# Selective scan: all steps that prepare the next chunk, but the projection, one state further back

### Which function is being tuned?

```python
x_dbl = jnp.einsum('bkdl,kcd->bkcl', xs, x_proj_w)
dts, Bs, Cs = jnp.split(x_dbl, [DT_RANK, DT_RANK + D_STATE], axis=2)
dts = jnp.einsum('bkrl,kdr->bkdl', dts, dt_w)
...
delta = jax.nn.softplus(dts + dt_bias[None, :, :, None])
...
def step(h, inp):
    d_t, x_t, B_t, C_t = inp
    dA = jnp.exp(d_t[..., None] * As)
    h = dA * h + (d_t * x_t)[..., None] * B_t[:, :, None, :]
    y = jnp.einsum('bkdn,bkn->bkd', h, C_t)
    return (h, y)
```

### What was edited?

`prepare` is the function of each engine that is called after state n. All its steps but the projection (n == 0 on TensorE) are called one state later: the copies of the rows of B and C and of the delta rows in state 2 instead of 1, the two delta products in 3 instead of 2, ScalarE's functions in 4 to 7 instead of 3 to 6, VectorE's in 8 to 10 instead of 7 to 9, and GpSimd's u in 11 instead of 10.

```diff
@@ -359,7 +359,7 @@
                             mm = pe.matmul(ps_p[0:104, 0, :], xproj[:, k, half, :], piece(xc, k, c, half),
                                            start=(half == 0), stop=(half == 1))
                         mm.then_inc(xd_ready, 1)
-                    if n == 2:
+                    if n == 3:
                         pe.wait_ge(dts_ready, t + (1 + LAST))
                         pe.matmul(ps_p[:, 0, :], dtw[96:104, k, 0:P], rest[96:104, :],
                                   start=True, stop=True).then_inc(dt_ready, 1)
@@ -421,7 +421,7 @@
                 act.sem_inc(delta_ready, LAST)
 
                 def prepare(n, k, c, t, s):
-                    if n == 1:
+                    if n == 2:
                         act.wait_ge(xd_ready, t + 1)
                         if not isinstance(t, int) or t >= 2:
                             act.wait_ge(rows_stored, 16 * t - 16)
@@ -429,28 +429,28 @@
                         act.activation(rows[s][:, :], ps_p[0:32, 0, :], ACT.Copy).then_inc(rows_ready, 1)
                         act.activation(rest[96:104, :], ps_p[96:104, 0, :], ACT.Copy).then_inc(dts_ready, 1)
 
-                    if n in (3, 4):
-                        half = n - 3
+                    if n in (4, 5):
+                        half = n - 4
                         act.wait_ge(dt_ready, 2 * t + (half + 1))
-                        if n == 3 and (not isinstance(t, int) or t >= 2):
+                        if n == 4 and (not isinstance(t, int) or t >= 2):
 
                             act.wait_ge(dbx_ready, t * ND + (FREE - ND))
                             act.wait_ge(pool_dbx_ready, t * NP - NP)
-                        if n == 3:
+                        if n == 4:
 
                             act.wait_ge(delta_ready, t + 1)
                         act.activation(u[s][:, half, :], ps_p[:, half, :], ACT.Abs,
                                        bias=wa("dt_b", 2 * k + half)).then_inc(abs_ready, 1)
                         act.activation(relu[:, half, :], ps_p[:, half, :], ACT.Relu,
                                        bias=wa("dt_b", 2 * k + half)).then_inc(relu_ready, 1)
-                    if n == 5:
+                    if n == 6:
                         act.wait_ge(abs_ready, 2 * t + 2)
                         act.wait_ge(relu_ready, 2 * t + 2)
                         act.activation(ps_p[:, :, :], u[s][:, :, :], ACT.Exp, scale=-1.0).then_inc(e_ready, 1)
-                    if n == 6:
+                    if n == 7:
                         act.wait_ge(e_ready, t + 1)
                         act.activation(delta[s][:, :, :], ps_p[:, :, :], ACT.Ln, bias=1.0).then_inc(ln_ready, 1)
-                    if n == 6:
+                    if n == 7:
                         act.activation(poly[:, :, :], ps_p[:, :, :], ACT.Square, scale=3.0 ** -0.5,
                                        bias=sq_bias[:, :]).then_inc(sq_ready, 1)
 
@@ -507,19 +507,19 @@
                 dve.sem_inc(state_saved, NS)
 
                 def prepare(n, k, c, t, s):
-                    if n == 7:
+                    if n == 8:
                         dve.wait_ge(ln_ready, t + 1)
                         dve.wait_ge(sq_ready, t + 1)
                         dve.scalar_tensor_tensor(delta[s][:, :, :], ps_p[:, :, :], 0.02, delta[s][:, :, :],
                                                  ALU.is_lt, ALU.add).then_inc(far_ready, 1)
                         dve.scalar_tensor_tensor(ps_p[:, :, :], poly[:, :, :], 13.0 / 16.0, ps_p[:, :, :],
                                                  ALU.add, ALU.mult).then_inc(near_ready, 1)
-                    if n == 8:
+                    if n == 9:
                         dve.wait_ge(far_ready, t + 1)
                         dve.wait_ge(near_ready, t + 1)
                         dve.tensor_tensor(ps_p[:, :, :], ps_p[:, :, :], delta[s][:, :, :],
                                           ALU.min).then_inc(log_ready, 1)
-                    if n == 9:
+                    if n == 10:
                         dve.wait_ge(log_ready, t + 1)
                         dve.wait_ge(relu_ready, 2 * t + 2)
                         dve.tensor_tensor(delta[s][:, :, :], ps_p[:, :, :], relu[:, :, :],
@@ -570,7 +570,7 @@
                 pool.memset(state[:, :, :, :], 0.0).then_inc(state_reset, 1)
 
                 def prepare(n, k, c, t, s):
-                    if n == 10:
+                    if n == 11:
                         pool.wait_ge(delta_ready, t + (1 + LAST))
                         pool.tensor_tensor(grid(u[s][:, :, :]), grid(delta[s][:, :, :]), piece(xc, k, c),
                                            ALU.mult).then_inc(u_ready, 1)
```

### Where does the old version spend its time?

How to read it: one execution, slowest core, us unless ns; L and a number is a source line. 1 busy time by engine, 2 the same in 40 slices (tenths; PEclk the granted TensorE clock), 3 DMA queues, 4 the chain that set the end, 5 groups by cost and what they waited for, 6 DMA issues and landing times. The chain is left out here.

```text
span 9059.5 us, 101563 instructions
## 1 busy us (share of the span) xinstructions
PE 7527.1 (83%) x27968; PEld 3670.6 (41%) x27968; DVE 6771.7 (75%) x8611; ACT 5199.8 (57%) x6470; POOL 3447.1 (38%) x1486
## 2 busy tenths in 40 slices
PE   6989989998889988997649999999666777777767
PEld 2322323223232333322327999998232223323243
DVE  1999999993799999996665665564777777777756
ACT  1555555552455555553334555553788999999931
POOL 0999999991699999993000000000000000000000
PEclk9998999999898999998879999998999988999879
DMA  1232233220232233320012333322000000000000
GB/s 42 101 105 98 98 103 106 101 96 1 81 107 101 97 107 109 103 96 30 0 53 44 53 52 52 52 53 69 1 0 0 1 0 1 0 1 1 1 1 17
DMA packets 223696, 483.29 MB, mean 53 GB/s; under 512 B 21784, under 2 KB 95768, under 8 KB 221600
## 3 DMA queue, kind: packets, MB, share of 16 engines
q1 hardware_dynamic: 223424, 480.13, 18.1%
HBM read 461.17 MB, written 18.87 MB: 53 GB/s over the span
## 5 line engine op out<-in xcount | busy, mean ns | idle before, releaser
L562 DVE TENSOR_TENSOR_SCAN h_b<-ps_da_b,state_b,dbx_b 128x512 f32<-128x512 f32 x2048 | 2501.8, 1273 | 181.7 <-ACT ps_da_b L473 136.5
L598 POOL TENSOR_TENSOR h_b<-h_b,c_all_b 128x1024 f32<-128x1024 f32 x1024 | 2397.2, 2357 | 224.9 <-ACT state_b L460 220.1
L390 PE MATMUL ps_y_b<-h_b,common_sb 128*128 128x512 f32 x4096 | 2198.7, 665 | 270.2 <-POOL h_b L598 255.6
L473 ACT ACTIVATE ps_da_b<-delta_b,neg_a_b 128x512 f32<-128x512 f32 x2048 | 1403.7, 691 | 1428.6 <-DVE h_b L562 1411.8
L390 PEld LDWEIGHTS ps_y_b<-h_b,common_sb 128*128 128x128 f32 x4096 | 764.0, 203 | 1661.4 <-issue 964.7
L1951 DVE TENSOR_SCALAR u_tok<-g_rep,f_bias 128x1024 f32<-128x1024 f32 (+11 forms) x1760 | 1036.1, 657 | 446.5 <-PE ps_s L1921 443.2
L1879 ACT ACTIVATE u_tok<-u_tok 128x4096 f32<-128x4096 f32 (+7 forms) x440 | 1311.0, 3015 | 51.0 <-DVE u_tok L1951 50.2
L1651 DVE TENSOR_TENSOR v_lo<-s_ps_v,v_hi 128x512 fp32r<-128x512 f32 x1024 | 693.1, 692 | 571.4 <-ACT v_hi L1622 568.6
L1921 PE MATMUL ps_s<-u_tok,w 128*32 128x512 f32 (+3 forms) x6336 | 777.6, 613 | 311.2 <-ACT u_tok L1879 308.8
L1622 ACT ACTIVATE v_hi<-s_ps_v 128x512 fp32r<-128x512 f32 x1024 | 614.0, 600 | 658.4 <-PE s_ps_v L1558 600.9
L586 POOL TENSOR_TENSOR dbx_b<-u_b,b_all_b 128x1024 f32<-128x1024 f32 x384 | 906.4, 2360 | 0.2
(11 more groups left out here) (325 smaller groups left out, 9096.7 us busy)
## 6 DMA issues: line engine op xcount, KB each, us to landing
c_all_b<-bc_rows SPq DMA_DIRECT2D x512, 512.0 KB, 3.6
b_all_b<-bc_rows SPq DMA_DIRECT2D x384, 256.0 KB, 3.4
phi_in<-phi_table SPq DMA_DIRECT2D x256, 256.0 KB, 4.9
spectrum<-x_spec SPq DMA_DIRECT2D x32, 256.0 KB, 4.7
spec_in<-spectrum SPq DMA_DIRECT2D x64, 128.0 KB, 2.8
xt<-in_x_cm_dram SPq DMA_DIRECT2D x4, 1024.0 KB, 7.9
bc_rows<-bc_rows_b SPq DMA_DIRECT2D x64, 64.0 KB, 3.2
x_spec<-in_m_plus_dram SPq DMA_DIRECT2D x4, 1024.0 KB, 6.9
```

The costliest lines, as they stand in the source:

```text
L390: pe.matmul(ps_y[:, half, :], cm("ident"), h[n % HR][:, half, :], start=(n == 0), stop=(n == NS - 1)).then_inc(y_summed, 1)
L473: act.activation(da[half][:, :], delta[s][:, half, :], ACT.Exp, scale=neg_a[:, k, half, n:n + 1]).then_inc(da_ready, 1)
L562: dve.tensor_tensor_scan(h[r][:, half, order], da[half][:, order], dbx[n % NR][:, half, order], state[:, k % 2, half, n:n + 1], ALU.mult, ...
L598: pool.tensor_tensor(h[n % HR][:, :, :], h[n % HR][:, :, :], halves(c_all[n // NQ % NR][:, n % NQ, :], 2), ALU.mult).then_inc(hc_ready, 2)
```

### How long did it take before?

| | us |
|---|---|
| median of 3 runs (9055.49 to 9061.9) | 9056.14 |
| the profiled execution's own time | 9061.33 |
| its span | 9059.5 |
| PE busy in the span | 7527.1 |
| DVE busy | 6771.7 |
| ACT busy | 5199.8 |
| POOL busy | 3447.1 |

### Faster or slower?

New time over old: 1.0226, so slower.

The changed kernel takes 9258.43 us (median of 4 runs, 9257.44 to 9263.42) against 9057.96 us for the kernel before: a ratio of 1.0226, with a 95% interval of 1.021 to 1.0242. It is slower by 200 us. The ratios in this document come with their intervals from the single runs and can differ by about 0.001 from the quotient of the two medians, which is 1.0221 here. The forecast way was right, the size was not: 9175 us was predicted, with a range that ended at 9245.

A forecast was written before the change was run, and what follows sets the result against it. VectorE was taken to pace the scan loop, waiting for ScalarE's decays at each chunk's start. About 2.3 us a chunk in 60 chunks made 140 us, less some 20 us hidden: 9175 us, range 9095 to 9245.

The forecast's parts named there:

- The forecast way: Whole kernel: slower, with a chance of 0.87, against 0.08 for faster and 0.05 for the same.
- GpSimd idles for 1.1 to 1.2 us and products 12 to 15 come that much later: GpSimd, u behind product 11: it idles some 1.1 to 1.2 us from 1011.89, putting states 12 to 15 later.
- by about as much: TensorE's sums and the write of y come later by about GpSimd's idle time, some 1.1 to 1.2 us.
- ScalarE's two copies of the projected rows, 1.18 us: ScalarE, state 2: copies behind the write of y, ahead of state 3's decays, add 1.18 us to the wait there.
- the 1.55 us that VectorE wins ahead of scan 2: VectorE's stop ahead of state 2's scan goes, but its 1.55 us are waited again; the write of y comes no earlier.
- everything between the chunk's start and GpSimd's u keeps its order: Between the chunk's start and GpSimd's u, everything keeps its order; no time was given for it.
- some 20 us come off: Of the 140 us over 60 chunks, some 20 us come off for chunks where other waits hide part.
- the two terms in the forecast: ScalarE's copies ahead of state 3 and GpSimd's idle time ahead of product 11, together about 2.3 us a chunk.

### Why was the prediction right in its way and short in its size?

**The main cause of the outcome is GpSimd's u behind product 11.** Here u is delta times x of the next chunk, and scan n, product n and sum n are what VectorE, GpSimd and TensorE do for state n: h, h times C, and the addition of that product to y. GpSimd takes its instructions in order: product 11 can't start before scan 11 is done and its last column saved, while the input of u is ready earlier. With u first, GpSimd worked on it during that wait. With u second it stands idle ahead of product 11 (2.23 us in the mean of the changed kernel) and makes u afterwards, in front of products 12 to 15. TensorE has to sum these before it can finish y, and VectorE's scan 3 of the next chunk waits for ScalarE, which first copies that y. With u alone moved, the kernel took 9250 us against 9066 (+2.13%, where the whole change costs +2.26%); with all moved but u it took 9076 (+0.12%). Of the loss of u alone, 1.26 us a chunk are GpSimd's delay and 1.77 us are TensorE's work behind it, done at a lower clock.

**Predicted: GpSimd idles for 1.1 to 1.2 us and products 12 to 15 come that much later.** Right in the delay. From scan 3 to product 12 the changed kernel takes 1.07 us more on average, and with u alone late it takes 1.26 us more. The idle time ahead of product 11 is 1.11 us with u alone late, but 2.23 us in the changed kernel: VectorE's late steps bring GpSimd to that point earlier, and it can only wait there. An instruction behind a blocked one waited with it, even where its own input was ready: at one boundary that was looked at, the input of u was complete at 1047.57, and u began at 1054.37. The Trainium skill, "PSUM — Partial Sum Buffer", section "Engine vs sequencer instructions", says that GpSimd's queue is strictly first in, first out; the trace agrees, with u at 1054.37, behind product 11 at 1052.06, and GpSimd idle for 2.23 us ahead of that.

**Predicted: TensorE's sums and the write of y come later "by about as much". This is the step that failed.** The stretch from product 12 to the projection of the next chunk did not just move, it grew by 1.21 us a chunk (8.43 to 9.64 us), 70 us in the 58 chunks whose boundaries are complete at both ends (the inner chunks), and the forecast had no term for it. TensorE waited longer for its products (2.89 us ahead of sum 12 on average, 0.14 us before), its granted clock fell, and at the boundary looked at two sums and a product of the B rows took 3.78, 2.07 and 3.75 us, where they took 1.98, 1.12 and 1.98 us before; nearly all of that stretch was at the lower of the two levels, 1.2 GHz. The mean granted clock in this stretch was 0.788 before and 0.676 after. With three unused products put into TensorE's waits of the changed kernel it was 0.848, the stretch took 8.63 us, and the kernel 9212 us instead of 9258. The kernel before paid this too in part of its chunks, and its trace showed it: chunks of 54.0 us had 7.2 us in this stretch at a granted clock near 0.9, and two chunks of 59.0 and 59.1 us had 12.0 and 12.1 us at 0.50. The Trainium skill, "TensorE: Matmul & The Clock Gate", section "What's actually happening", says that the clock gate follows how busy the array has been of late. By that rule a longer wait ahead of a burst can make the burst itself slower, and the traces agree: the mean clock fell as the wait grew, and rose when the wait was filled.

**Predicted: ScalarE's two copies of the projected rows, 1.18 us, now behind the write of y, are added ahead of scan 3.** Right in the changed kernel: the write of y to scan 3 went from 2.15 to 3.19 us, and with the copies put ahead of the write of y inside the same state it was 2.09 us again. In the total the term is worth less than its size. That edit took 38 us off and not 64 (58 x 1.10), as TensorE's stretch grew by 0.68 us.

**Predicted: the 1.55 us that VectorE wins ahead of scan 2 are only waited again.** Right in kind. At the boundary looked at it waits 3.11 us there, now for a sum of TensorE's.

**Predicted: everything between the chunk's start and GpSimd's u keeps its order.** Wrong, and hidden by the late u. VectorE's steps on the next delta, one state later, let scans 8 to 10 come earlier, so that product 9 starts 24.00 instead of 24.78 us after scan 3 (means, with all moved but u). In that kernel the stretch from scan 3 to product 12 falls from 38.92 to 38.14 us, and this pays for most of the copies. With u back and the copies ahead of the write of y as well, the kernel took 9014 us, 0.55% less than the one before. Some 9013 us were expected, but the parts differ: 1.25 us are won up to product 12 and 0.39 us lost behind it.

**Predicted: some 20 us come off because other waits hide part of it.** No sign of that: 58 x 3.29 = 191 us are in the inner chunks, and 200 in all. With 1.07 + 1.04 = 2.11 us in 58 chunks the two terms in the forecast made 122 us; most of the rest is the 70 us of the term that it lacked.

Open: why the clock falls in the whole stretch at some boundaries and in a part of it at others. No run here separates the causes.

### What carries over to other kernels?

On an engine that runs in order, ask of each pair of neighbours whose input comes first, and put the one with the ready input in front of the one that waits; moving all steps of a pipeline back by one slot changes such pairs on some engines and not on others, so each engine is to be checked alone. Work that ScalarE can do while it waits for a sum belongs ahead of that wait: behind it the two copies cost 1.10 us a chunk, ahead of it none, though only 38 of these 64 us came off the kernel's time. When a wait ahead of TensorE in a critical chain gets longer, count the work behind it at the lower clock too, not just the wait; here that was the larger part with u alone late (1.77 us against 1.26).

### What did the runs show of the hardware that was not expected?

Unused products in TensorE's waits made the kernel faster: three a chunk (1.13 us for the one and 1.99 us for the two at one boundary) brought 9258 us down to 9212 us, with the mean granted clock of the stretch from product 12 to the projection up from 0.676 to 0.848. And waits of only 1.54 and 2.89 us, ahead of sums 11 and 12, in a loop that keeps TensorE busy for 86% of the time (1461.84 of the 1700 us from 400 to 2100 us of the changed kernel's trace), went with a stretch of 11.69 us at a granted clock of 0.56.
